# New order of the seven products of a step, work moved behind the next quarter's first seed, and row stores moved into the next group

## What was changed

Three parts. (1) The order of a step's products becomes 1, 2, (0 of the next step), 3, 4, 6, 5, with the waits, the order of the first loads and VectorE's and ScalarE's work to match: bank C is copied to `gP` after product 2 and bank B is added to it after product 3 (before, B was copied after product 3, and then C added), and the sum and activation `g12` after product 6 come ahead of product 5's activation `g21`. (2) The pull of slot 5 is left out in quarters 0 to 2 of a group; as many units are pulled in the next quarter, on ScalarE right behind its first seed, on VectorE behind the first copy of bank B. (3) The stores of the finished rows `cac` to `r_d`, which GpSimd issued at the end of a group of `F` = 0, are issued in the first two steps of the next group; in the second group of `F` = 0 the loads that replace them move from all four steps to the last two.

```diff
-FIRST = (1, 2, 3, None, 4, 5, 6)
+FIRST = (1, 2, None, 3, 4, 6, 5)
...
             if F and g:
                 return 0
+            if slot == "first":
+                return pulls(F, g, qq - 1, 4) if qq else 0
+            if slot == 5 and qq < NQ - 1:
+                return 0
...
                     if i == 3:
                         t.wait_ge(h_u, 2 * n + 1)
+                    if i == 6:
+                        t.wait_ge(h_u, 2 * n + 2)
                     if i == 5:
-                        t.wait_ge(h_u, 2 * n + 2)
-                    if i == 6:
                         t.wait_ge(h_c, 2 * n + 1)
...
                 n2 = q * JQ + 2
-                t.wait_ge(h_g, 4 * n2 + 3)
+                t.wait_ge(h_g, 4 * n2 + 4)
...
                 if jj >= 2:
-                    sc.wait_ge(h_g, 4 * n - 5)
-                    sc.wait_ge(h_u, 2 * n - 2)
+                    sc.wait_ge(h_g, 4 * n - 4)
+                    sc.wait_ge(h_c, 2 * n - 3)
...
                 seed(q, qq, 0)
+                pull(wk, pulls(F, g, qq, "first"))
...
                     if jj:
-                        sc.wait_ge(h_c, 2 * n)
-                        act(g12[(n - 1) % 2], g12[(n - 1) % 2], j - 1, F)
                         sc.wait_ge(h_sm, 2 * n - 1)
                         hi_part(jj - 1, SP1, 3, 2)
...
                         pull(wk, pulls(F, g, qq, "b"))
+                        pull(wk, pulls(F, g, qq, "c"))
+                        sc.wait_ge(h_c, 2 * n + 2)
+                        act(g12[n % 2], g12[n % 2], j, F)
                         sc.wait_ge(f_p[5], n + 1)
                         act(g21, bank(B), j + 16, F)
-                        sc.wait_ge(h_g, 4 * n + 3)
+                        sc.wait_ge(h_g, 4 * n + 4)
                         hi_part(jj, g21, 2, 1)
-                        pull(wk, pulls(F, g, qq, "c"))
...
+                pull(wk, pulls(F, g, qq, "first"))
                 for jj in range(JQ):
                     for sl in ("a", "b", "c"):
                         pull(wk, pulls(F, g, qq, sl))
+                    if qq == 0 and 0 < q <= 2 * NQ:
+                        for i in ((0, 2, 4, 6), (1, 3, 5, 7), (), ())[jj]:
+                            r_store(gp, q // NQ - 1, q - 1, i)
                     if F == 0 and qq == 0:
-                        for i in ((0, 2), (4, 6), (1, 3), (5, 7))[jj]:
+                        for i in (((0, 2), (4, 6), (1, 3), (5, 7)), ((), (), (0, 2, 4, 6), (1, 3, 5, 7)))[g][jj]:
                             if g:
                                 gp.wait_ge(row_st[i], 16)
                             rest_load(gp, g, i)
...
-                if not F and qq == NQ - 1:
-                    for r in (1, 0):
-                        for p in range(NP):
-                            gp.wait_ge((c_12, c_21)[r], NP * q + p + 1)
-                            gp.wait_ge((c_11, c_22)[r], NP * q + p + 1)
-                            t = (8 * g + 2 * p + r) * 128
-                            gp.dma_start(out=r_d[t:t + 128, :],
-                                         in_=cac[:, (2 * p + r) * 1024:(2 * p + r + 1) * 1024]
-                                         ).then_inc(row_st[2 * p + r], 16)
...
                 if part == 0:
-                    v.wait_ge(h_g, 4 * n)
+                    v.wait_ge(h_g, 4 * n - 1)
...
                 else:
                     v.wait_ge(h_sm, 2 * n - 1)
+                    v.wait_ge(h_g, 4 * n)
...
                     if jj:
-                        v.wait_ge(h_hi, 4 * n - 2)
-                        lo_part(jj - 1, g21, 2, 1)
+                        sums(n, 0)
                     if jj < JQ:
                         v.wait_ge(f_p[1], n + 1)
                         if n > 1:
                             v.wait_ge(h_sm, 2 * n - 3)
                         v.tensor_copy(g12[n % 2], bank(B)).then_inc(h_u, 1)
+                        if jj == 0:
+                            pull(wk, pulls(F, g, qq, "first"))
                     if jj:
-                        sums(n, 0)
                         sums(n, 1)
+                        v.wait_ge(h_hi, 4 * n - 2)
+                        lo_part(jj - 1, g21, 2, 1)
                     if jj < JQ:
+                        v.wait_ge(f_p[2], n + 1)
+                        if n:
+                            v.wait_ge(h_sm, 2 * n)
+                            v.wait_ge(h_lo, 4 * n - 3)
+                        v.tensor_copy(gP[:, 0:512], bank(C)).then_inc(h_u, 1)
                         pull(wk, pulls(F, g, qq, "a"))
...
                     if jj < JQ:
                         v.wait_ge(f_p[3], n + 1)
-                        if n:
-                            v.wait_ge(h_lo, 4 * n)
-                        v.tensor_copy(gP[:, 0:512], bank(B)).then_inc(h_u, 1)
-                        v.wait_ge(f_p[2], n + 1)
                         v.wait_ge(h_u, 2 * n + 2)
-                        v.tensor_tensor(gP[:, 0:512], bank(C), gP[:, 0:512], ALU.add).then_inc(h_c, 1)
+                        v.tensor_tensor(gP[:, 0:512], bank(B), gP[:, 0:512], ALU.add).then_inc(h_c, 1)
```

More of the change, by code:

```diff
@@ L637, in first_operands @@
                     for r, (j, k) in {0: ((0, (0, 0)),), 1: ((1, (0, 1)),), 2: ((2, (0, 2)),),
-                                      3: ((3, (0, 3)), (4, (1, 0)), (5, (0, 4)))}.get(i, ()):
+                                      3: ((3, (1, 0)), (4, (0, 3)), (5, (0, 4)))}.get(i, ()):
                         sy.dma_start(out=ring_[:, r * 1024:(r + 1) * 1024], in_=w1p_d[j, k]
@@ L1443, in ff_sync @@
                             if n >= NG * NQ * JQ + 2:
-                                sy.wait_ge(f_p[6], n - 1)
+                                sy.wait_ge(f_p[5], n - 1)
                             elif n == NG * NQ * JQ:
                                 sy.wait_ge(us_st, 32)
-                                sy.wait_ge(f_p[6], n)
+                                sy.wait_ge(f_p[5], n)
                             b = (n % 2) * 384
@@ L1771, in ff_gpsimd, with r_store @@
                     y_store(gp, g, 3)
-                if not F and qq == NQ - 1:
-                    for r in (1, 0):
-                        for p in range(NP):
-                            gp.wait_ge((c_12, c_21)[r], NP * q + p + 1)
-                            gp.wait_ge((c_11, c_22)[r], NP * q + p + 1)
-                            t = (8 * g + 2 * p + r) * 128
-                            gp.dma_start(out=r_d[t:t + 128, :],
-                                         in_=cac[:, (2 * p + r) * 1024:(2 * p + r + 1) * 1024]
-                                         ).then_inc(row_st[2 * p + r], 16)
             for k in range(8):
                 gp.wait_ge(row_st[k], 16 * 6)
+        def r_store(gp, g, q, i):
+            p, r = divmod(i, 2)
+            gp.wait_ge((c_12, c_21)[r], NP * q + p + 1)
+            gp.wait_ge((c_11, c_22)[r], NP * q + p + 1)
+            t = (8 * g + i) * 128
+            gp.dma_start(out=r_d[t:t + 128, :], in_=cac[:, i * 1024:(i + 1) * 1024]).then_inc(row_st[i], 16)
         def y_scale(gp, g, q, k, ev):
```

## What the kernel has to compute

```python
# x: (8, 2048, 1024); one batch entry per core; H=1024, FF=4096
def attn_block(x):
    q, k, v = heads(x@Wq+bq), heads(x@Wk+bk), heads(x@Wv+bv)
    qn, kn = normed(elu(q)), normed(elu(k))
    ctx = qn @ (kn.T @ v) / 8
    a = layernorm(ctx @ Wo + bo + x, g1, be1)
    h = gelu(a @ W1 + b1)                     # 1024 -> 4096
    return layernorm(h @ W2 + b2 + a, g2, be2)
def ffn(x):                                   # ternary weights and a low-rank term
    h = bitlinear(x, w_fc) + gate * (x @ v.T @ fast_b.T @ u.T)
    return bitlinear(relu(h)**2, w_proj)
x = x + attn_block(layernorm(x))
x = x + ffn(layernorm(x))
```

## Baseline

| quantity | value |
|---|---|
| time, median of 3 (lowest to highest) | 3180.86 us (3175.49 to 3351.61) |
| the profiled execution's own time | 3199.9 us |
| its span (slowest core; all cores 3153.8 to 3198.4) | 3198.4 us |
| TensorE busy | 2823.7 us, 88% |
| VectorE busy | 1946.9 us, 61% |
| ScalarE busy | 1177.4 us, 37% |
| GpSimd busy | 689.1 us, 22% |
| mean granted TensorE clock, by core | 0.950 to 0.957 |
| first stage's matmuls (L1543) busy | 1050.5 us, from 808.9 us on |
| second stage's matmuls (L1593) busy | 987.5 us |

### One profiled run, no edit

The page is one execution under the profiler, slowest core; times in us unless marked ns, Lnnn a source line. Parts: engine busy times, 40 slices in busy tenths (PEclk is TensorE's granted clock), DMA queues, the critical chain, the costliest instruction groups (busy, mean ns, idle before and its releaser), DMA issues.

```text
span 3198.4 us, 44430 instructions; the slowest of 8 cores (3153.8 to 3198.4 us)
## 1 busy us (share of the span) xinstructions
PE 2823.7 (88%) x12753; PEld 1237.4 (39%) x12753; DVE 1946.9 (61%) x2680; ACT 1177.4 (37%) x1742; POOL 689.1 (22%) x1067
## 2 busy tenths in 40 slices
PE   5899979998998999877989799878798897899997
PEld 2444434443443434333434344323333343344443
DVE  5787655677666666553667575743767765445545
ACT  3344335553334343332415132322533532323422
POOL 2444301212232323111120211211022124100014
PEclk9999989999999999898999899988899898899999
DMA  7787628989876878698865756696344359422223
GB/s 202 220 236 220 194 80 273 287 264 213 252 245 208 251 223 239 159 206 225 211 197 150 191 164 188 187 194 170 120 147 154 122 169 187 124 69 75 74 67 127
DMA packets 428652, 582.25 MB, mean 182 GB/s; under 512 B 225360, under 2 KB 285048, under 8 KB 428414
## 3 DMA queue, kind: packets, MB, share of 16 engines
q1 hardware_dynamic: 348222, 306.73, 38.0%
q0 software_dynamic: 80192, 272.68, 27.7%
HBM read 360.63 MB, written 169.37 MB: 166 GB/s over the span
## 4 chain that ended last, share of the span: by engine, by line
PE 42%; DVE 15%; DMA 13%; SPq 10%; issue 9%; ACT 8%; POOL 1%; DVEq 1%; ACTq 0%; POOLq 0%
PE ps L1543 14%; PE ps L1593 13%; PE ps L1240 11%; SPq L621 7%; PE ps L1292 3%; DVE hq L1846 2%; DMA thr<-thr_d 2%; DMA fcp<-mkt 2%; ACT hq L1650 2%; DVE cac L1942 1%; DMA pjp<-mkt 1%; DMA quad<-w2q 1%; DVE quad L384 1%; DMA quad<-w1q 1%; DVE mkt L247 1%
## 5 line engine op out<-in xcount | busy, mean ns | idle before, releaser
L1543 PE MATMUL ps<-xo,ring 128*128 128x512 bf16 x4480 | 1050.5, 393 | 174.5 <-DVE g12b L1889 55.8
L1593 PE MATMUL ps<-ring,hq 128*128 128x512 bf16 x4416 | 987.5, 385 | 82.4 <-DMA ring<-w2p 49.0
L1543 PEld LDWEIGHTS ps<-xo,ring 128*128 128x128 bf16 x4480 | 445.1, 101 | 765.8 <-issue 288.3
L1593 PEld LDWEIGHTS ps<-ring,hq 128*128 128x128 bf16 x4416 | 432.8, 99 | 628.2 <-issue 135.4
L1942 DVE TENSOR_TENSOR cac<-ps,cac 128x512 f32<-128x512 f32 x336 | 209.5, 683 | 125.0 <-PE ps L1593 125.0
L384 DVE TENSOR_TENSOR quad<-quad,thr 128x512 f32<-128x512 f32 x128 | 87.9, 687 | 241.4 <-ACT quad L363 185.8
L362 ACT ACTIVATE mkt<-quad 128x512 bf16<-128x512 f32 x128 | 79.3, 619 | 303.4 <-DMA fcp<-mkt 138.2
L1650 ACT CAST hq<-SP 128x1024 bf16<-128x1024 f32 x128 | 134.1, 1047 | 132.0 <-DVE SP L1857 105.4
L1846 DVE TENSOR_TENSOR hq<-SP,hq 128x1024 bf16<-128x1024 f32 x128 | 154.8, 1221 | 42.3 <-ACT hq L1650 39.3
L284 ACT CAST mkt<-quad 128x512 bf16<-128x512 f32 x180 | 109.4, 615 | 177.5 <-DVE quad L474 60.6
L247 DVE TENSOR_TENSOR mkt<-quad,mkt 128x512 bf16<-128x512 f32 x180 | 123.3, 686 | 69.8 <-ACT mkt L284 68.9
(11 more groups left out here) (218 smaller groups left out, 3542.9 us busy)
## 6 DMA issues: line engine op xcount, KB each, us to landing
ring<-w1p SPq DMA_DIRECT2D x224, 256.0 KB, 3.8
ring<-w2p SPq DMA_DIRECT2D x224, 256.0 KB, 4.7
ring<-fcp SPq DMA_DIRECT2D x224, 128.0 KB, 2.3
ring<-pjp SPq DMA_DIRECT2D x112, 256.0 KB, 2.8
w1p<-mkt POOLq DMA_DIRECT2D x84, 256.0 KB, 4.7
w2p<-mkt POOLq DMA_DIRECT2D x84, 256.0 KB, 5.1
xop<-mkt POOLq DMA_DIRECT2D x84, 256.0 KB, 4.7
xs<-x SPq DMA_DIRECT2D x32, 512.0 KB, 7.9
```

The source lines that it names most:

```text
L1543: m = t.matmul(dst, w[:, wl * 512 + k * 128:wl * 512 + k * 128 + 128], xo[:, ((i * 2 + xl) * 4 + k) * 512:((i * 2 + xl) * 4 + k + 1) * 512 ...
L1593: m = t.matmul(bank(dst[p]), hq[:, hb:hb + 128], w[:, wl * 512:wl * 512 + 512], start=(i in (0, 4) and jj == 0 and pi == 0), stop=(jj == J ...
```

## Timing with the edit

The edit hardly moved the run time (+0.49%).

The changed kernel takes 3196.26 us (median of 14 runs, 3180.28 to 3456.01) where the kernel before takes 3185.01 us (3165.72 to 3412.01). The ratio is 1.0049, with a 95% interval of 1.0026 to 1.0072: half a per cent slower, clear of the measurement, where 3% faster was forecast. All ratios leave out executions in which the cores of a die were held at a lower clock; where fewer than three were left, the times themselves are given.

A forecast was written before the change was run, and what follows sets the result against it. The prediction took TensorE, busy 88% of the span from 809 us on, to bound the kernel. Its terms: 3181 - 113 (waits) + 35 (new waits) - 25 (clock) = about 3078; it predicted 3080 us, range 3025 to 3150.

The forecast's parts named there:

- TensorE sets the pace: it is busy 88%: From 809 us on, both feed-forward stages: TensorE is the bound, busy 88% of the span, and its idle time can be won.
- One more product between the copy of bank B and product 3: First stage: product 0 of the next step, put before product 3, cuts the wait for g12 from 68 to about 12 us.
- Product 5's waits for the copy into gP: First stage: with product 5 moved to the end, its waits for gP fall from 30 to about 8 us.
- The waits for the seed: Product 1, first stage: late seeds come from pulled work ahead; 51 to about 25 us, a quarter's first step staying structural.
- 35 us of new waits: Product 5 waiting for the sum itself, up to six units in a quarter's first step, and transfers met earlier give back about 35 us.
- The clock: TensorE runs at half its granted clock after a long wait; some 20 such waits gone give 25 us.
- The waits on the last adds into cac: Product 0, first stage: the pulled slot ahead of the last adds goes, so the wait falls from 19 to 10 us.
- The moved stores: Stores of finished rows, moved by the change: off the path, so given no gain.
- The way to the other side: VectorE's strict order, blocked by first-step units and sums ahead of g12's copy: waits only rename, perhaps 40 us more, 3220 us.

## Afterwards

### Why the prediction was wrong

The forecast was 3080 us, 3% faster; the kernel became 0.5% slower (ratio 1.0049, interval 1.0026 to 1.0072).

**The main cause.** In the second layer TensorE does not set the pace in the first stage. VectorE and ScalarE hand the work of a step back and forth in a loop of their own, 15.08 us from one sum into gP to the next, while TensorE's step has about 13.0 us of matmuls; TensorE waits out the difference wherever its next dependence on that loop stands, so while the loop sets the pace another order of products changes which product waits and hardly how long. The change left the loop in place and lengthened it to 15.49 us, because VectorE's copy of bank B into g12 and all behind it now stand behind two sums that wait for ScalarE's activation of g12. First-stage waits went from 176 to 185 us a core, those of the last group of 1024 rows, in which no preparation of later work is mixed in, from 28 to 30. What the place of the copy cost was measured: with the copy alone put back ahead of the sums the kernel took 0.9966 of before (0.993 to 1.0001) and not 1.0049 (1.0026 to 1.0072), about 0.8%, more than the whole slowdown. That the loop is what TensorE waits for in the second layer was shown from both sides. With VectorE's sum into g12 moved forward, ahead of the low part of gP, and TensorE's new order as it was, the loop took 13.37 us, the last group's waits fell from 30 to 9 us, and two runs took 3139.5 and 3154.3 us beside 3168.6 us of the kernel before. With ScalarE's squaring left out and the old order kept, the loop took 13.02 us, those waits fell from 28 to 13, and the time to 0.9861 of before (0.9835 to 0.9887).

Point by point:

- "TensorE sets the pace: it is busy 88%": the step that failed. VectorE was busy 53% and ScalarE 54% of the last group's first stages in the kernel before, and still the two together were the slower side, since they wait for each other: VectorE stood idle for 4.59 us a step until ScalarE had cast gP, the operand that the two work on. Busy shares hide a loop of two engines.
- One more product between the copy of bank B and product 3 was to take product 3's waits for the copy into g12 from 68 to 12 us: they rose to 118 us on the slowest core. The slack was counted from product 1; the copy is late because of the chain that begins at product 3 of the step before. From there to the next product 3 there are six products in both orders, and in a quarter's last step only five in the new one, which has no product 0 to put in. Of the growth (51 us, from 71 to 122 as a mean of cores), 36 lay in that last step. With product 4 put ahead of product 3 there, its wait fell from 69 to 37 us, but the time (0.9982 of before, 0.9936 to 1.0028) was not clearly better.
- Not costed at all: the copy behind the sums. With the copy alone put back ahead of them, product 3's waits fell from 122 to 62 us, in the first layer (51 to 32) as in the second (71 to 31). Products 5 and 6 and the second stage took back some 45 us of the 60.
- Product 5's waits for the copy into gP, forecast to fall from 30 to 8 us: they fell to 12. Near the forecast, but the sum of the waits did not fall with them.
- The waits for the seed (ScalarE's copy of bank A to bank B ahead of product 1), forecast to fall from 51 to 25 us: they fell to 16. The mechanism was right, but the units of other work that had been pulled ahead of the seed were not free behind it. With the units alone moved, on the kernel before, the seed's waits fell by 26 us, those of products 5 and 3 rose by 17 and 13 us, and the time was 1.0004 of before (0.9961 to 1.0046). The forecast's "35 us of new waits" was the term mis-sized: the new waits took all that the old ones gave.
- The clock, 25 us for some 20 long waits gone: idle spells of over 2 us went from 44 to 46 a core, so none was won. The term hung on waits that did not go. With the copy put back they fell to 37, and the mean granted clock by core was 0.959 to 0.967 where the changed kernel had 0.954 to 0.960.
- The waits on the last adds into cac, 19 to 10 us: 22 us. They did not fall with the pulled slot that had stood ahead of those adds.
- The moved stores, nothing: with them put back the kernel took 3200.1 and 3216.2 us beside 3180.3 to 3213.0 us, which does not settle it; TensorE's idle time was 5 us longer.
- The way to the other side, that "the waits only change their names", named VectorE's order and the sums ahead of the copy. That is what happened, at a fraction of its price (half a per cent, some 15 us, where 40 were named).

What stays open: how the 0.5% adds up, and the first layer. The second layer's longer first stages give 13.6 us, but the first layer gave back some 9 us in the same pair of profiles, which were one of the slower executions before and the fastest after. How much of the 0.8% that the copy's place cost goes through the longer loop was not shown either. The first layer holds over half of the first-stage waits (95 of 176 us before, 91 of 185 after), and no stretch of it shows a loop bare, since units of other work run in every step. What was shown there is that the waits moved: the seed's fell from 39 to 8 us and product 3's rose from 27 to 51, most of which went with the copy put back (to 32). Why TensorE waits there at all stays open; the sum into g12 moved forward left that layer's waits at 95 us.

### What to carry to other kernels

Before reordering the engine that waits, measure the period of the engines it waits for, from one instruction to the same one a step later, in a stretch where nothing in between waits for the first engine: if it is longer than the first engine's own work in a step, no order of that engine helps, and the period is what must be cut. Count slack from where the late chain begins, not from the last thing that it needs. An engine that waits for another inside a step (4.59 us here) has room for work that is ready: one sum moved there took 34 us of TensorE's waits away, and the whole reordering none.

The Trainium skill, "Perfetto Trace Analysis", section "Optimization Strategies", advises to work on the engines that block the critical path when the matmul engine idles for others. This case agrees: one VectorE instruction moved took 34 us of TensorE's waits away, and the reordered matmuls none.

### What the hardware showed that was not expected

How steady the loop is: eleven of its twelve rounds in the last group of the changed kernel (core 5) took 15.48 or 15.49 us and one 15.84 us, with VectorE 61% and ScalarE 37% busy over the span. In these rows, on VectorE an independent instruction of 0.69 us follows the one before it after 0.60 us, one that needs its result after 0.79 us; ScalarE starts 0.78 us after the start of the VectorE sum that it waits for. In VectorE's own rows of the kernel before, core 5:

```profile
2739.69 0.69 DVE L1856 TENSOR_TENSOR SP<-g12a,gP 128x512 f32<-128x512 f32 x1
2740.30 0.68 DVE L1857 TENSOR_TENSOR SP<-gP,g12a 128x512 f32<-128x512 f32 x1
...
2741.08 0.69 DVE L1861 TENSOR_TENSOR SP<-SP,gP 128x512 f32<-128x512 f32 x1
2741.88 0.69 DVE L1863 TENSOR_TENSOR SP<-g,SP 128x512 f32<-128x512 f32 x1
```

The second sum starts 0.61 us after the first; the fourth needs the third and starts 0.80 us after it. In this loop, made of dependent steps, it is the 0.8 us that counts and not the 0.6 us. The Trainium skill, "Perfetto Trace Analysis", section "DVE / Act Engine Instruction (TENSOR_ADD, Activation, etc)", has the profile's window end at the write's acknowledgment, while the next instruction may fetch once the one before has executed; the overlap of 0.08 us in the first pair (0.69 us long, followed after 0.61) agrees.
